# Folding the input of a spectral layer's first transform, and moving its weight, x-tile and statistics work

**Profiler page.** The page is one execution under the profiler, slowest core; times in us unless marked ns, Lnnn a source line. Parts: engine busy times, 40 slices in busy tenths (PEclk is TensorE's granted clock), DMA queues, the critical chain, the costliest instruction groups (busy, mean ns, idle before and its releaser), DMA issues.

```text
span 889.2 us, 19578 instructions; the slowest of 8 cores (878.6 to 889.2 us)
## 1 busy us (share of the span) xinstructions
PE 768.6 (86%) x8340; PEld 636.5 (72%) x8340; DVE 533.5 (60%) x758; ACT 543.5 (61%) x693; POOL 307.0 (35%) x196
## 2 busy tenths in 40 slices
PE   3877966629969989999999998978987999999996
PEld 1335425524339979999999994328986999999995
DVE  0211312004866767878788873984776878788784
ACT  1111201505769927787878773668956787878772
POOL 0000000000000006777777771000004777777773
PEclk9998977958979999999999999998998999999997
DMA  8999899666937730555665559926760455454544
GB/s 271 328 339 317 278 339 336 179 214 208 339 99 330 311 116 26 167 190 188 194 198 182 182 175 331 322 81 284 283 238 1 143 166 172 161 178 157 184 150 163
DMA packets 93494, 189.43 MB, mean 213 GB/s; under 512 B 10848, under 2 KB 79072, under 8 KB 88288
## 3 DMA queue, kind: packets, MB, share of 16 engines
q1 hardware_dynamic: 89096, 170.22, 56.9%
q10 hardware_dynamic: 4312, 17.96, 6.1%
HBM read 119.47 MB, written 68.68 MB: 212 GB/s over the span
## 4 chain that ended last, share of the span: by engine, by line
PE 74%; DMA 13%; ACT 4%; DVE 4%; issue 3%; POOL 1%; SPq 0%; ACTq 0%; DVEq 0%
PE psum L679 13%; PE psum L704 13%; PE psum L695 12%; PE psum L670 11%; DMA image<-x_modes 9%; PE psum L686 6%; PE psum L620 6%; PE psum L223 4%; PE psum L630 4%; PE psum L254 2%; PE psum L279 2%; ACT image L716 2%; PE psum L605 1%; DMA y<-resid 1%; DMA resid<-normed 1%
## 5 line engine op out<-in xcount | busy, mean ns | idle before, releaser
L813 POOL TENSOR_TENSOR soft<-soft,sign 128x1024 f32<-128x1024 f32 x64 | 146.2, 2285 | 564.8 <-ACT soft L793 564.8
L520 POOL TENSOR_TENSOR freq<-soft 128x512 f32<-128x512 f32 x128 | 160.6, 1276 | 5.0
L679 PEld LDWEIGHTS psum<-wht_full,gathered 128*128 128x128 f32 x1024 | 126.7, 195 | 11.5 <-issue 6.0
L704 PE MATMUL psum<-wht_full,along_h 128*128 128x128 f32 x1024 | 126.8, 278 | 7.8 <-DVE along_h L932 7.7
L679 PE MATMUL psum<-wht_full,gathered 128*128 128x128 f32 x1024 | 127.8, 279 | 5.7 <-ACT gathered L732 5.7
L704 PEld LDWEIGHTS psum<-wht_full,along_h 128*128 128x128 f32 x1024 | 120.8, 194 | 9.9 <-issue 9.9
L695 PE MATMUL psum<-wht_full,freq 128*128 128x128 f32 x1024 | 126.4, 277 | 0.4 <-POOL freq L520 0.3
L670 PE MATMUL psum<-mix,image 128*128 128x128 f32 x1024 | 119.2, 280 | 6.7 <-ACT image L716 5.1
L670 PEld LDWEIGHTS psum<-mix,image 128*128 128x128 f32 x1024 | 118.3, 197 | 7.3 <-issue 5.2
L695 PEld LDWEIGHTS psum<-wht_full,freq 128*128 128x128 f32 x1024 | 120.9, 194 | 0.8 <-issue 0.8
L897 DVE TENSOR_TENSOR soft<-psum,thr 128x1024 f32<-128x1024 f32 x64 | 78.4, 1225 | 65.6 <-ACT psum L785 65.6
(11 more groups left out here) (63 smaller groups left out, 842.8 us busy)
## 6 DMA issues: line engine op xcount, KB each, us to landing
image<-x_modes SPq DMA_DIRECT2D x16, 2048.0 KB, 23.0
resid<-normed SPq DMA_DIRECT2D x126, 256.0 KB, 3.0
y<-resid SPq DMA_DIRECT2D x63, 512.0 KB, 3.2
image<-x_conv SPq DMA_DIRECT2D x54, 512.0 KB, 14.2
normed<-image SPq DMA_DIRECT2D x12, 2048.0 KB, 6.9
image<-mode_w ACTq DMA_DIRECT2D x8, 2048.0 KB, 26.5
xin<-x_conv SPq DMA_DIRECT2D x10, 512.0 KB, 6.0
normed<-image SPq DMA_DIRECT2D x8, 512.0 KB, 5.2
```

The costliest lines, as they stand in the source:

```text
L520: engine.tensor_tensor(freq[:, i % 2, s], part[:, :, 0], part[:, :, 1], op).then_inc(freq_made, 1)
L679: mm = pe.matmul(psum[:, bank + o, at:at + P], gathered[:, o, t, f], k["wht_full"][:, :], start=True, stop=True)
L704: mm = pe.matmul(psum[:, bank + o, W * r + P * s:W * r + P * s + P], along_h[:, s, o, P * r:P * r + P], k["wht_full"][:, :], start=True, s ...
L813: pool.tensor_tensor(part, part, sign[:, i % 2, :], ALU.mult).then_inc(soft_made, 1)
```

**Old kernel.**

- time, three runs: median 896.05 us (891.6 to 905.31)
- profiled execution, its own time: 891.02 us
- its span, slowest core: 889.2 us (cores: 878.6 to 889.2)
- granted TensorE clock, cores: 0.940 to 0.948
- PE, DVE, ACT, POOL busy: 86%, 60%, 61%, 35%
- DMA moved: 189.43 MB, mean 213 GB/s
- x groups: image<-x_modes: 16 loads of 2,048 KB, 23.0 us to landing (median)
- weights: image<-mode_w: 8 loads of 2,048 KB, 26.5 us to landing
- copy into cols (L351), DVE: 128x132, x64, 380 ns each
- DVE operation over 128x1024 (L897): 1,225 ns each
- statistics of a piece (L847), DVE: 128x512, x128, 680 ns each

**Task.**

```python
# layer 0: x is (16, 64, 256, 256) fp32
x_ft = rfft2(x)                                  # 16 x 16 modes kept at the top, and 16 x 16 at the bottom
top = einsum('bixy,ioxy->boxy', x_ft[:, :, :16, :16], w1)
bot = einsum('bixy,ioxy->boxy', x_ft[:, :, 256-16:, :16], w2)
x_spec = irfft2(out_ft)                          # out_ft: zeros but for top and bot
h = gelu(x_spec + conv_w @ x + conv_b + x)
h = group_norm(h, 32 groups) * gn_w + gn_b       # two channels a group
# layer 1
f = fwht2(h)                                     # Walsh-Hadamard along w and h
f = quaternion_mix(f)                            # 64 x 64, over channels
f = sign(f) * max(|f| - T, 0)
y = ifwht2(f) + h
```

**Modification.**

- The h transform uses the symmetry of cosine and sine: x is laid out so that rows h and h + 128 stand side by side, DVE makes their sum and difference (`fold`; of the second half of the channels only the sum, its difference is taken by PE with a negated table), and PE multiplies even frequencies with the sums and odd ones with the differences, 32 columns of weights each instead of 64.
- Image 0's w transform and the copies of its spectrum go in three parts, one behind each of groups 8 to 10; each image has its own `cols`; image 0's modes are made at group 11, the constants at group 13.
- Weight chunks are issued after groups 12, 13, 14 and 15 (1, 2, 2, 3 chunks) instead of after 10, 12, 13, 14 and 15 (1, 1, 2, 3, 1), into places in another order.
- The mode scratch in DRAM has another layout: a store writes 4 KB in one piece for each of its 12 rows. All four last stores are on SP.
- Of x_conv tiles, three are issued by ACT at frequency 28 of the mixing, three by SP after the kept modes have landed, the rest after the rows; before, five right behind the kept loads, three at the start of `images`, the rest after the rows.
- The statistics of the first 24 units are aggregated at unit 24 and enter the group matmul on their own; the last 8 units are aggregated at the end.

```diff
-X_EARLY = 5
-X_SOON = 8
+X_EARLY, X_FIRST, X_SOON = 5, 3, 6
 X_AHEAD = {STEPS - 3: (5, 9), STEPS - 2: (9, 13), STEPS - 1: (13, 19), STEPS: (19, ROW_UNITS)}
 PAIR = 2
...
-    LAST_ON_SP = 2
-    WEIGHTS_AT = {-6: (0,), -4: (1,), -3: (2, 3), -2: (4, 5, 6), -1: (7,)}
+    WEIGHT_PLACES = (4, 5, 0, 1, 2, 3, 6, 7)
+    WEIGHTS_AT = {-4: (0,), -3: (1, 2), -2: (3, 4), -1: (5, 6, 7)}
+    MODES_AT, CONSTANTS_AT = per_image + 3, per_image + 5
+    FOLDS = 3
+    SLOTS_OF_K = [PARITY * (k % 2) + k // 2 for k in range(MODES + 1)]
+    SLOTS_OF_K += [PARITY * (k % 2) + (MODES + k) // 2 for k in range(1, MODES + 1)]
...
-        xin = t["image"][:, 0:HL * W // 2].rearrange("p (n c q) -> p n c q", n=BUFS, c=GROUP)
+        xin = t["image"][:, 0:HL * W // 2].rearrange("p (n s u q) -> p n s u q", n=BUFS, s=2, u=2)
+        folded = t["image"][:, 3 * HL * W // 4:].rearrange("p (n f q) -> p n f q", n=2, f=4)
         chunk_places = t["image"].rearrange("p (n q y o) -> p n q y o", n=chunks, q=XS, o=C)
-        wts = [chunk_places[:, (k + chunks // 2) % chunks] for k in range(chunks)]
-        fwd_h, fwd_w = sb("fwd_h", [P, 2, NPP]), sb("fwd_w", [P, 2, NY])
+        wts = [chunk_places[:, place] for place in WEIGHT_PLACES]
+        fwd_h, fwd_w = sb("fwd_h", [P, 3, NPP]), sb("fwd_w", [P, 2, NY])
...
-        cols = sb("cols", [P, 2, NP, C])
-        raw = sb("raw", [P, batch, NP, NY])
-        kept_modes = sb("kept_modes", [P, NX, MODES // YP, batch * PRODUCTS, YP])
+        cols = sb("cols", [P, 2, 2 * PARITY, C])
+        first_cols = t["image"][:, HL * W // 2:HL * W // 2 + 4 * PARITY * C]
+        cols_of = [first_cols.rearrange("p (s k c) -> p s k c", s=2, c=C), cols]
+        raw = sb("raw", [P, batch, 2 * MODES + 1, NY])
+        kept_modes = sb("kept_modes", [P, NX, MODES // YP, YP, batch * PRODUCTS])
...
-            queue.dma_start(mixed_dram[STORED * n:STORED * n + STORED, j].rearrange("q m e -> m q e"),
-                            mixed[n][NY * j:NY * j + ROWS_OUT]).then_inc(modes_stored, 16)
+            put = mixed_dram.rearrange("y b p j q e -> (y b p) j q e")[:, j, STORED * n:STORED * n + STORED]
+            queue.dma_start(put, mixed[n][NY * j:NY * j + ROWS_OUT]).then_inc(modes_stored, 16)
...
-                for j in range(TILES if n + 1 < NX // STORED else LAST_ON_SP):
+                for j in range(TILES):
                     store_modes(sp, n, j)
             sp.wait_ge(modes_stored, 16 * STORES * (NX // STORED))
             load_kept(sp, t, mixed_dram, 0, (0,))
-            for i in range(X_EARLY):
-                sp.dma_start(t["xin"][:, i].rearrange("p f q -> p (f q)"), a["x_conv"][0, i]
-                             ).then_inc(t["x_in"][i], 16)
...
-                pe.wait_ge(x_in[g % BUFS], 16 * (g // BUFS) + 16)
                 n = g % 2
                 for u in range(2):
                     if g >= 2:
                         pe.wait_ge(h_copied, 2 * (g - 2) + u + 1)
-                    for j in range(2):
-                        for s in range(2):
-                            c0 = 4 * u + 2 * j
-                            mm = pe.matmul(psum[NPP * j:NPP * j + NPP, 2 * n + u, :], fwd_h[:, s, :],
-                                           xin[:, g % BUFS, c0:c0 + 2, W * s:W * s + W],
-                                           start=(s == 0), stop=(s == 1))
+                    pe.wait_ge(folds_made, FOLDS * g + 2 + u)
+                    if u == 0:
+                        pieces = [(0, 0, folded[:, n, 0]), (1, 1, folded[:, n, 2])]
+                    else:
+                        pieces = [(0, 0, folded[:, n, 1]), (1, 1, xin[:, g % BUFS, 0, 1]), (1, 2, xin[:, g % BUFS, 1, 1])]
+                    for parity, table, moving in pieces:
+                        for j in range(2):
+                            at = NPP * (2 * j + parity)
+                            mm = pe.matmul(psum[at:at + NPP, 2 * n + u, :], fwd_h[:, table, :],
+                                           moving[:, 2 * W * j:2 * W * j + 2 * W],
+                                           start=table < 2, stop=u == 0 or table != 1)
                     mm.then_inc(h_done, 1)
...
-            def along_w(b):
+            def along_w(b, parts):
                 pe.wait_ge(t_copied, 2 * per_image * (b + 1))
                 if b >= 1:
                     pe.wait_ge(w_copied, len(K_BANKS) * b)
-                for k0, k1, bank in K_BANKS:
+                elif len(K_BANKS) - 1 in parts:
+                    pe.wait_ge(t_copied, 2 * (per_image + len(K_BANKS) - 2) + 1)
+                for k0, k1, bank in K_BANKS[parts.start:parts.stop]:
...
-                if (g + 1) % per_image == 0:
-                    along_w(g // per_image)
+                if per_image <= g + 1 < per_image + len(K_BANKS):
+                    along_w(0, range(g + 1 - per_image, g + 2 - per_image))
+            along_w(1, range(len(K_BANKS)))
...
             def load_weights(k):
-                if k >= chunks - BUFS:
-                    act.wait_ge(h_done, 2 * (groups - chunks + k + 1))
                 act.dma_start(wts[k].rearrange("p q y o -> p (q y o)"), a["mode_w"][k]).then_inc(w_in[k], 16)
...
+                if q == NX - XS:
+                    for i in range(X_FIRST):
+                        act.dma_start(t["xin"][:, i].rearrange("p f q -> p (f q)"), a["x_conv"][0, i]
+                                      ).then_inc(t["x_in"][i], 16)
...
-            act.wait_ge(mode_copied, NX)
-            for j in range(LAST_ON_SP, TILES):
-                store_modes(act, NX // STORED - 1, j)
...
+            def fold(g):
+                dve.wait_ge(x_in[g % BUFS], 16 * (g // BUFS) + 16)
+                for piece, u, op in ((0, 0, ALU.add), (2, 0, ALU.subtract), (1, 1, ALU.add)):
+                    if g >= 2:
+                        dve.wait_ge(h_done, 2 * (g - 2) + u + 1)
+                    first, second = xin[:, g % BUFS, 0, u], xin[:, g % BUFS, 1, u]
+                    dve.tensor_tensor(folded[:, g % 2, piece], first, second, op).then_inc(folds_made, 1)
...
+            fold(0)
             for g in range(groups):
+                if g + 1 < groups:
+                    fold(g + 1)
                 copy_transposed(g)
-                if g == per_image + 4:
+                if g == MODES_AT:
+                    make_modes(0)
+                if g == CONSTANTS_AT:
                     make_constants()
-                if g % per_image == 0 and g >= per_image:
-                    make_modes(g // per_image - 1)
...
-            for j in range(X_EARLY, X_SOON):
+            sp.wait_ge(kept_in, KEPT_LOADS * 16)
+            for j in range(X_FIRST, X_SOON):
                 load_x(sp, 0, j)
...
+                        pe.wait_ge(early_ready, b + 1)
+                        pe.matmul(psum[:, bank, 0:2], k["group"][:, 0], early[:, :], start=True, stop=False)
                         pe.wait_ge(stats_ready, b + 1)
-                        mm = pe.matmul(psum[:, bank, 0:2], k["group"][:, :], st[:, 2:4], start=True, stop=True)
+                        mm = pe.matmul(psum[:, bank, 0:2], k["group"][:, 1], st[:, 2:4], start=False, stop=True)
...
+                        if i == EARLY_UNITS - 1:
+                            link(op)
+                            link(dve.bn_aggr(early[:, :], parts[:, 0:2 * EARLY_UNITS].rearrange("p a s -> p (a s)")))
+                            dve.scalar_tensor_tensor(early[:, 1:2], early[:, 0:1], early[:, 0:1], early[:, 1:2],
+                                                     ALU.mult, ALU.add).then_inc(early_ready, 1)
                         if i == ROW_UNITS - 1:
                             link(op)
-                            link(dve.bn_aggr(st[:, 2:4], parts.rearrange("p a s -> p (a s)")))
+                            link(dve.bn_aggr(st[:, 2:4], parts[:, 2 * EARLY_UNITS:].rearrange("p a s -> p (a s)")))
...
-        mixed_modes = nc.dram_tensor("mixed_modes", [NX, TILES, 2 * 3 * batch, YS * C], FP32, kind="Internal").ap()
+        mixed_modes = nc.dram_tensor("mixed_modes", [2, batch, 3, TILES, NX, YS * C], FP32, kind="Internal").ap()
...
-    fwd_h = np.zeros((H, NPP))
-    fwd_h[:, :MODES + 1] = np.cos(angle)
-    fwd_h[:, MODES + 1:NP] = np.sin(angle[:, 1:])
+    fwd_h = np.zeros((P, 3, NPP))
+    for parity in range(2):
+        both = np.cos(angle[:P, parity::2]), np.sin(angle[:P, 2 - parity::2])
+        both = np.concatenate(both, axis=1)
+        fwd_h[:, parity, :both.shape[1]] = both
+    fwd_h[:, 2] = -fwd_h[:, 1]
...
-    x_modes = x.reshape(-1, C // 8, 8, P, 2 * W).transpose(0, 1, 3, 2, 4).reshape(-1, C // 8, P, 8 * 2 * W)
+    x_modes = x.reshape(-1, C // 8, 2, 2, 2, 2, P, W).transpose(0, 1, 6, 5, 2, 4, 3, 7).reshape(-1, C // 8, P, 8 * 2 * W)
```

More of the change, by code:

```diff
@@ L22 @@
 NX = NY = 2 * MODES
-NP, NPP = 2 * MODES + 1, 64
+PARITY = MODES + 1
+NPP = 32
 TILES = 4
@@ L59 @@
 NORM_AHEAD = 8
+EARLY_UNITS = 24
 def schedule():
@@ L100, in load_kept @@
 def load_kept(queue, t, mixed_dram, b, halves):
```

(60 more changed lines are left out.)

**Effect.** Faster: a run takes 0.8% less time than it did.

| | before | changed |
|---|---|---|
| time, median of 7 runs | 894.97 us | 884.96 us |
| ratio, 95% interval | | 0.992 (0.9895 to 0.9944) |
| profiled execution, its own time | 891.02 us | 883.87 us |
| its span, slowest core | 889.2 us | 882.1 us |
| spans of the cores | 878.6 to 889.2 | 873.0 to 882.1 |

The account below looks back on a forecast made before the run. The prediction took the first 160 us to be bound by the input stream (50 MB at about 335 GB/s). Its terms summed as 10 + 1 + 3 + 2 = 16 us, from 893 to 896 to about 878 us, range 867 to 891.

Parts of the forecast that it names:

- mixing ends at 162, just behind the last weights: Mode mixing on PE: modes ready at about 142, mixing ends at 162 instead of 171.6, 10 us less.
- 142 had been forecast: Start of mode mixing: modes ready at about 142 us, instead of 152.4.
- forecast for 157 to 159: Input stream: the last weights land at 157 to 159 us, just before mixing ends.
- instead of 116: Input stream: with later weights, the last x lands at about 116 us instead of 127.
- 1 us had been added, for the folds: Behind the last x: DVE's fold passes cost 1 us at the end.
- The DMA hole at 84 to 92 us: Input stream: splitting the first image's W transform over three groups should close this hole (233 GB/s).
- Kept loads and rows: Behind the mixing: kept-mode load without x tiles beside it, 1 us less; PE's issue gaps behind it, 3 us less.
- The 3 us for the gaps between the rows' matmuls: PE's issue gaps behind the kept-mode load: three x tiles loading instead of eight, 3 us less.
- The statistics: Final statistics of two images: aggregating a quarter leaves 0.5 of 1.9 us on the chain, 2 us less in all.
- the backlog on DVE that was feared: Final statistics: some DVE backlog takes back part of the gain, leaving 2 us in all.
- The way it could have become slower: x stream: DVE sets its pace at 7 to 8 us per group, 905 us; slower by over 2%: 0.05.

**Why the prediction was right in its direction and wrong in its size.**

The forecast was 878 us, a gain of 16 us. The gain measured is 7 us (ratio 0.992, and 0.995 when measured again).

**The main cause.** The kernel is faster because weights are issued later, so that the last x loads share the DMA engines with fewer of their bytes. That one line, put alone into the kernel before, gave a ratio of 0.9942 (0.9919 to 0.9965), 5 of the 7 us: the last x was first worked on at 116.1 us instead of 125.7 (mean of the cores), and while its load was under way 1.7 MB of weights were moved instead of 4.5. In a kernel with this line, the tiles and the statistics alone, the last x load was issued at 101.2 us on the slowest core (100.8 before), and took 17.7 us instead of 26.2. The early statistics add 1.4 us in each image, by the traces. The fold, the w transform in three parts and the mode layout bring nothing measurable together: with all three left out the ratio was 0.9931, with them 0.992 and 0.995. These parts do not add up: the changed kernel with the tiles placed as before, or with the statistics as before, has the late weights too, and measured 0.9984 each, with intervals that hold 1. In their profiled executions the last x came at 120, mixing started at 149 instead of 138.6, and it ended at 170 instead of 166.4, so little of what the late weights bring alone was left there. What each part is worth beside the others, these runs do not settle.

**The step that failed: "mixing ends at 162, just behind the last weights", 10 us of the 16.** It ended at 168.1, 2.6 us sooner than before. It began at 147.3 where 142 had been forecast, and took 20.8 us, much as before (20.5); and the last weights, forecast for 157 to 159, landed at 161.6. Four things were off.

- The last x landed at 118.1 instead of 116. It shared with fewer weights, as forecast, but not with few. Weights are held back by groups, not by time, and the groups before the last ran ahead: five chunks were issued before it landed, on the slowest core at 98.2, 108.3 and 113.7 us. Before it had been seven, at 95.8, 105.7, 110.7 and 120.8. While the last load was under way, 3.4 MB of weights were moved in the mean of the cores (4.5 before, 1.7 with the late weights alone). The Trainium skill ("DMA: Bandwidth & Descriptors", section "Queues, rings and completion order") says that a DMA engine goes round robin between the queue rows that have work. The trace agrees: over the 26.2 us of the last x load, SP's queue moved 3.9 MB and ACT's 4.5 in the kernel before, 4.9 and 4.1 in the changed one.
- From last x to mixing it took 29.2 us instead of 24.5; 1 us had been added, for the folds. That part came true: the two folds ahead of the first matmul cost 2.5 us and the h transform behind them took 4.5 us instead of 6.2. What had been put at nothing is the rest. The second image's w transform took 14.2 us instead of 11.9, in longer gaps (3.6 us instead of 2.3) and slower matmuls (10.6 us instead of 9.6); it took 14.1 to 14.3 us in all four executions with the fold and 11.8 to 12.2 in the five without. Why the fold lengthens it stays open. And from there to the mixing, where the modes are made, it took 6.0 us instead of 4.4, by the new layout in SBUF: DVE's operations over 64x240 took 0.47 us instead of 0.33 and ACT's negation 1.11 us instead of 0.65. With the fold out it was 25.7 us from last x to mixing, with the layout out as well 24.3.
- An earlier start would not have given the 10 us either. With the late weights alone mixing started at 138.6, 8.7 us sooner than in the changed kernel, and ended at 166.4. There the last chunk of weights landed at 164.6 on the slowest core, and 3.1 us of matmuls followed. In nine profiled executions, of eight kernels, mixing started somewhere between 138.6 and 150.2 and ended between 166.4 and 170.7.
- The reason is the last chunk, which hardly moves. It landed at 163.5 before, at 161.6 in the changed kernel, and between 161.6 and 164.7 in all nine. The forecast took the weights of the kernel before to be in by about 162 (its slowest core had them at 164.5) and put the new ones at 157 to 159. With the last 64 matmuls behind the chunk, which took 3.1 us on the slowest core with the late weights alone, mixing could not end before about 165 (an estimate from 161.6 and 3.1): some 6 us of gain there, not 10.

The DMA hole at 84 to 92 us was closed, as forecast (335 GB/s instead of 233), and brought nothing that shows at the last x: without fold and layout, the kernel with the w transform in three parts had it at 120.3 us, the one with the transform in one piece at 116.9. In the first, weights are issued sooner too, beside the last x (the first chunk at 99.7 instead of 105.1 us, mean of the cores). That closing the hole gives its time to the weights is argued from these two, which differ in more than the transform.

**The smaller terms.** Kept loads and rows were put at 4 us (1 and 3) and came to 2.8 (0.4 and 2.4): the kept loads became quicker, 3.1 us against 6.3 on the slowest cores, and most of that went to slower stores ahead of them (5.2 us to landing against 3.0), which run beside three x tiles. SP issues the stores one after another, and the last was issued 4.5 us behind the end of mixing (4.2 before, 2.5 with late weights alone); on the slowest core the chain of waits runs through these issues from 164.6 us on, while PE mixes until 168.3. The 3 us for the gaps between the rows' matmuls were about right: in the mean of the cores they summed to 10.1 us before and 7.4 after. With the tiles placed as before the whole kernel had 0.9984 (0.9951 to 1.0018), but other kernels with either placement took the same 29.8 us over this stretch, so what the tiles bring to the time is 0 to 3 us and is not settled. The statistics were put at 2 us and came to 2.8: the backlog on DVE that was feared did not show. With them undone the kernel had 0.9984 (0.9957 to 1.001).

**The way it could have become slower** was DVE as the pace of the x stream, since it folds the next group before it copies this one. It did not happen: three folds of 1.2 us and four copies leave DVE idle within each group (44 of 64 us busy from 20 to 84 us on the slowest core), and DMA ran at 335 to 338 GB/s on each core from 20 to 158 us.

**The sum that came out**: 2.6 us at the end of mixing, 2.8 us up to the first convolution, 2.8 us in the statistics, and 0.7 us lost in the first convolution stage, 7.5 us against spans that are 7.2 us shorter in the mean.

**What to carry to other kernels.**

Where a stage needs two inputs that arrive by one saturated resource, bringing one forward pushes the other back: before pricing it, work out when the stage would end if the first input came at once, by the last arrival of the other and by the stage's own length. In this case that check, from the profile before, would have capped this term: the last chunk of weights landed at 163.5 us, and the 64 matmuls behind it add some 1.9 us (127 take 3.7), so mixing could not have ended before about 165.4, against 170.7. And of a change with six parts, try the one line alone that changes the order of the transfers first: here it gave 5 us by itself, where the whole change gave 7.

**What the runs showed of the hardware.**

- PE's mixing runs in blocks of 127 matmuls with as many weight loads, with a gap between blocks that the profile calls issue. While the DMA engines were full (share about 1.0) the longest gap per core was 3.2 to 4.3 us with the late weights alone; with the engines half busy (from 158 us in the changed kernel) 11 of 15 gaps took 0.2 to 0.9 us and four took 1.1 to 2.7. The first gap between the rows' matmuls was 4.8 to 5.2 us (means of the cores) in the three kernels that issue eight x tiles just ahead of it, and 2.5 to 3.7 in the six executions with six, three of them earlier. The DMA rows hold a packet of 16,384 bytes of the kind "instruction" for each of these gaps: in the mixing and the rows of all cores of the nine executions, each of the 349 gaps of 1 us or more ended 0.8 to 1.8 us after such a packet had landed. The Trainium skill ("Runtime: NRT & Kernel Launch", section "Instruction fetch mechanics") says that instructions are refilled by DMA in blocks of 256 (16 KiB) and that this is mostly hidden. Block length and packet size agree with the trace; the hiding doesn't while large loads are in flight. No run took the refills away.
- An output written in single elements, each 6 elements from the last, instead of in pairs of neighbours 12 apart, made DVE's operation over 64x240 take 0.47 us instead of 0.33. ACT's over 128x512, which reads and writes that way, took 1.11 us instead of 0.65.
- The h transform's 16 matmuls of 128x512 on the last x took 3.7 us at a granted clock of 1.00 (2.4 GHz) on the twelve cores, of the sixteen of the two kernels with late weights and nothing else ahead of the mixing, where PE had stood idle for under 0.5 us before them. In the kernel before, after 5 to 8 us of idle time, they took 5.2 to 6.7 us at 0.54 to 0.71, in part at 1.2 GHz.
- The cores of one execution differ early: the last x landed anywhere from 116.0 to 120.7 us on the eight cores of the changed kernel, and from 114.8 to 122.9 when it was executed again.
